# A decoder kernel's linear attention: side work of a head moved behind the next projected tile

## The chip, the cores and the metric

The kernel runs on one core of a Trainium2 chip. The metric is the device time of one execution in microseconds (us); lower is better.

## What is computed

Two decoder layers on an input of 4 sequences of 256 tokens, 256 wide (1024 tokens, eight tiles of 128). The change touches only the first block, a linear attention with 16 heads of 128, in chunks of 64 tokens:

```
q, k, v = hs @ q_w.T + q_b, hs @ k_w.T + k_b, hs @ v_w.T + v_b      # (B, L, 16, 128)
beta    = softplus(hs @ b_w.T + b_b)
qn, kn  = l2norm(q / sqrt(128)), l2norm(k / sqrt(128))
attn    = einsum(qn, kn) inside each chunk of 64, times a mask (causal, decaying)
out     = einsum(attn * mask, beta * v) * silu(hs @ og_w.T)
x       = x + out @ o_w.T + o_b
```

Behind it come a cross attention, a low-rank feed-forward block, a softmax attention, a latent cross attention and a mixture of experts. They are the same in both kernels.

## The kernel before, in words

Each engine has its own instruction stream, written out by hand; semaphores order the engines among each other, and an engine does its stream strictly in order. A head `h` is eight steps, one for each tile `t` of 128 tokens. The loops over heads run two heads a round (`j` is the head's parity; buffers for values, gates and weights exist twice). Head 0 and head 1 stand ahead of the loop, and ScalarE's last two heads behind it.

TensorE, `head` (L1801): each step is `project_tile` (L1745), six matmuls of 128x512 that make query, key, value and output gate of a tile in one of three PSUM banks. The operands are split into a high and a low part, hence three products for each half of the depth. Between the projections stands side work. `turn_queries(h, n)` (L1760), called turn n in this text, transposes query and key of tiles 2n and 2n+1 into the one bank `TQ`; it waits for the copy of the turn before out of that bank, and for both tiles' bias adds. `scores` (L1770) is 16 matmuls for the head before, `values` (L1783) 8 for each half of the tiles, `turn_head` (L1794) transposes the gated output of the head before that. Turns 0, 1 and 2 belong to the head that is being projected; turn 3, scores and values to the head before it.

VectorE, `head_rows` (L919): `take_tile` (L900) waits for ScalarE's tanh of the tile, adds the biases to query and key (L911) and to values (L912), and makes the gate (L915). `norms_of` (L864) reads the sums of squares of the head before, `scale_of` (L869, four small operations on 128x16 and 128x8 values, L872 to L877) finishes the inverse norms, `mask_scores` (L880) applies mask and scale to four tiles of scores, and `gate_out` (L889) multiplies four tiles of output by norm and gate.

ScalarE, `head_columns` (L1394): tanh of the gate columns (L1400), `squares` of the tile before (L1372), `columns` (L1382), which copies a turn out of the bank `TQ` (L1385), `weights_hi` (L1351), which rounds the next head's weights (L1356), and `head_out` (L1387), which copies the transposed output of two heads ago.

GpSimd runs two instructions a head: `norm_power` (L668, the power -1/2 of the sums, L671) and `weights_lo` (L646, the low part `W_lo` of the next head's weights, L649, as soon as `weights_hi` is done). SyncE's queue waits for `W_lo` before it loads the weights of the head after (L596, L597).

A PSUM bank of a projection is free for tile `t + 3` once VectorE has read tile `t`. `tq_ok` counts the copies of turns, `qkv_ok` the tiles whose biases are added, `gated_ok` the gate groups, `outT_ok` the output copies.

Of the kernel before, what the change touches and what calls it, by code (L numbers as in the profile page):

```python
# [20 lines left out]
H0, D0, CHUNK = 16, 128, 64  # L21
# [181 lines left out]
def decoder(nc, a, out):  # L203
    with ExitStack() as kept:
# [596 lines left out]
        def _(v):  # L801
# [62 lines left out]
            def norms_of(g, j):  # L864

                v.wait_ge(sq_ok, NT * g + NT)
                nc.vector.tensor_scalar(norm[:, 0, :], sumsq[:, j].rearrange("p n t -> p (n t)"), NORM_FLOOR, None, ALU.max).then_inc(ss_read, 1)  # L867

            def scale_of(g):  # L869

                v.wait_ge(ss_pow, g + 1)
                link(nc.vector.scalar_tensor_tensor(out=norm[:, 2, :], in0=norm[:, 1, :], scalar=-0.5,  # L872
                                                    in1=norm[:, 1, :], op0=ALU.mult, op1=ALU.mult))
                link(nc.vector.tensor_tensor(norm[:, 2, :], norm[:, 2, :], norm[:, 0, :], ALU.mult))
                link(nc.vector.scalar_tensor_tensor(out=norm[:, 3, :], in0=norm[:, 2, :], scalar=1.5,
                                                    in1=norm[:, 1, :], op0=ALU.add, op1=ALU.mult))
                link(nc.vector.tensor_tensor(norm[:, 3, NT:2 * NT], norm[:, 3, NT:2 * NT],  # L877
                                             beta[:, :, ds(g, 1)].rearrange("p t o -> p (t o)"), ALU.mult))

            def mask_scores(g, n):  # L880

                v.wait_ge(sc_mm, 2 * g + n + 1)
                for t in range(4 * n, 4 * n + 4):
                    ins = nc.vector.scalar_tensor_tensor(out=attn[:, t, :], in0=SC[n][:, t % 4, :],
                                                         scalar=norm[:, 3, NT + t:NT + t + 1], in1=mask[:, :],
                                                         op0=ALU.mult, op1=ALU.mult)
                ins.then_inc(masked, 1)

            def gate_out(g, j, n, after):  # L889

                if after and n == 0:
                    v.wait_ge(tr_mm, 2 * g)
                v.wait_ge(pv_mm, 2 * g + n + 1)
                for t in range(4 * n, 4 * n + 4):
                    ins = nc.vector.scalar_tensor_tensor(out=gated[:, t, :], in0=OV[n][:, t % 4, :],
                                                         scalar=norm[:, 3, t:t + 1], in1=gate[:, j, t, :],
                                                         op0=ALU.mult, op1=ALU.mult)
                ins.then_inc(gated_ok, 1)

            def take_tile(h, j, t, after, bias_after):  # L900

                if t == 0:
                    v.wait_ge(ld_b[j], 16 * bias_after + 16)
                    if after > 1:
                        v.wait_ge(gated_ok, 2 * h - 2)
                if after or t >= 4:
                    v.wait_ge(tq_mm, 4 * h + (t - 4) // 2 + 1)
                    v.wait_ge(sq_ok, NT * h + t - 3)

                v.wait_ge(tanh_done, NT * h + t + 1)  # L910
                nc.vector.tensor_tensor(qk_tok[:, t % 4, :], PJ[t % 3][:, 0:2 * D0], qkv_b[:, j, 0:2 * D0], ALU.add)  # L911
                nc.vector.tensor_tensor(v_tok[:, j, t, :], PJ[t % 3][:, 2 * D0:3 * D0], qkv_b[:, j, 2 * D0:3 * D0],  # L912
                                        ALU.add).then_inc(qkv_ok, 1)

                nc.vector.scalar_tensor_tensor(out=gate[:, j, t, :], in0=tanh_g[:, t % 2], scalar=1.0,  # L915
                                               in1=PJ[t % 3][:, 3 * D0:4 * D0], op0=ALU.add,
                                               op1=ALU.mult).then_inc(pj_read, 1)

            def head_rows(h, j, after, pairs):  # L919

                for t in range(NT):
                    take_tile(h, j, t, after, pairs)
                    if after and t == 0:
                        norms_of(h - 1, 1 - j)
                    if after and t == 2:
                        scale_of(h - 1)
                        mask_scores(h - 1, 0)
                    if after and t == 3:
                        mask_scores(h - 1, 1)
                    if after and t in (6, 7):  # L930
                        gate_out(h - 1, 1 - j, t - 6, after > 1)

            head_rows(0, 0, 0, 0)


# [272 lines left out]
            for s in range(STEPS):  # L1208
                row_max(s)
                if s % 2 == 0:  # L1210
                    n = (s + 4) // 2
# [5 lines left out]
                else:  # L1217
                    n = (s + 5) // 2
# [126 lines left out]
        def _(act):  # L1345
# [5 lines left out]
            def weights_hi(h, j, after, src=w_new):  # L1351

                act.wait_ge(ld_w, 16 * h + 16)
                if after:
                    act.wait_ge(pj_mm, NT * h - NT)
                nc.scalar.copy(W_hi[:, j].rearrange("p k c -> p (k c)"), src).then_inc(w_hi, 1)  # L1356
# [15 lines left out]
            def squares(h, j, t, after):  # L1372

                if after or t:
                    act.wait_ge(sq_ok, NT * h + t)
                act.wait_ge(qkv_ok, NT * h + t + 1)
                for n in range(2):
                    ins = nc.scalar.activation(sq_out[:, n, :], qk_tok[:, t % 4, n * D0:n * D0 + D0], ACT.Square,  # L1378
                                               accum_out=sumsq[:, j, n, t:t + 1])
                ins.then_inc(sq_ok, 1)  # L1380

            def columns(h, n):  # L1382

                act.wait_ge(tq_mm, 4 * h + n + 1)
                nc.scalar.copy(qkT[:, :, n * S:n * S + S], TQ).then_inc(tq_ok, 1)  # L1385
# [8 lines left out]
            def head_columns(h, j, after, more):  # L1394

                for t in range(NT):
                    act.wait_ge(pj_mm, NT * h + t + 1)
                    if after or t >= 2:
                        act.wait_ge(pj_read, NT * h + t - 1)
                    nc.scalar.activation(tanh_g[:, t % 2], PJ[t % 3][:, 3 * D0:4 * D0], ACT.Tanh,  # L1400
                                         scale=0.5).then_inc(tanh_done, 1)
                    if t:
                        squares(h, j, t - 1, after)
                    if t in (3, 5, 7):
                        columns(h, (t - 3) // 2)
                    if after and t == 0:
                        columns(h - 1, 3)
                    if more and t == 1:
                        weights_hi(h + 1, 1 - j, after)
                    if after > 1 and t == 4:  # L1410
                        head_out(h - 2)
                squares(h, j, NT - 1, after)

# [13 lines left out]
                    head_columns(2 * i + j, j, 2, True)  # L1427
            head_columns(H0 - 2, 0, 2, True)
            head_columns(H0 - 1, 1, 2, False)
            columns(H0 - 1, 3)  # L1430
            head_out(H0 - 2)
            head_out(H0 - 1)

# [282 lines left out]
        def _(pe):  # L1716
# [66 lines left out]
            def values(g, j, n, after):  # L1783

                if after:
                    pe.wait_ge(outT_ok, 2 * g + n - 1)
                else:
                    pe.wait_ge(bt_abs, 1)
                pe.wait_ge(masked, 2 * g + n + 1)
                for t in range(4 * n, 4 * n + 4):  # L1790
                    ins = mm(OV[n][:, t % 4, :], attn[:, t, :], v_tok[:, j, t, :], start=True, stop=True)  # L1791
                ins.then_inc(pv_mm, 1)

            def turn_head(g, n):  # L1794

                pe.wait_ge(gated_ok, 2 * g + n + 1)
                for t in range(4 * n, 4 * n + 4):
                    ins = nc.tensor.transpose(OV[n][:, t % 4, :], gated[:, t, :], ident[:, :])
                ins.then_inc(tr_mm, 1)

            def head(h, j, after):  # L1801

                for t in range(NT):
                    project_tile(h, j, t, after)
                    if after:
                        if t == 0:
                            turn_queries(h - 1, 3, after)
                        if t == 1:
                            scores(h - 1, after > 1)
                        if t in (5, 6):  # L1810
                            values(h - 1, 1 - j, t - 5, after > 1)
                        if t in (2, 3) and after > 1:
                            turn_head(h - 2, t - 2)
                    if t in (2, 4, 6):
                        turn_queries(h, t // 2 - 1, after)

            pe.wait_ge(consts, 1)
# [538 lines left out]
```

## Time and profile before

| what | value |
|---|---|
| runs | 984.75, 986.8, 986.9 us (median 986.8) |
| the profiled execution | 985.93 us, of which the span of instructions 984.1 us |
| granted TensorE clock, mean | 0.98 of full speed |
| TensorE matmul busy | 920.6 us (94%), 5572 instructions |
| VectorE busy | 630.6 us (64%) |
| ScalarE busy | 517.9 us (53%) |
| GpSimd busy | 406.9 us (41%) |

All times in the profile count from the start of the span. The linear attention lies between 23 and 337 us: head 0 from 23.2, head 1 from 47.3, heads 2 to 14 from 67.5 (18.4 each), head 15 from 306.7, the last projection ends near 324.5, and the output projection follows at 336.97. A matmul's row lasts from its issue until its result is written, so rows of neighbouring matmuls overlap; the distance between starts says what one costs. A timeline row with `x4` stands for four instructions in a run. The text in brackets is the idle time ahead of an instruction and whose instruction ended it; a gap that is covered by the tail of the matmul before it has no bracket and shows in the starts alone.

### The profile page before, as it was taken

Reading aid. Unit: us, or ns where it says so; the run is one execution under the profiler, and the core shown is the slowest. Engines: PE = TensorE matmul, PEld = TensorE weight load, DVE = VectorE, ACT = ScalarE, POOL = GpSimd, SP = SyncE. Lnnn points to the kernel's source line nnn. Section 1 sums busy time; section 2 is a strip of 40 time slices with the busy share of each in tenths; the row PEclk is TensorE's granted clock in tenths of the full one; section 3 lists DMA queues with packets and bytes.
Section 4 is the critical chain, followed back from the end, with each engine's and each line's share of the span. In section 5 each row is a group of like instructions: output and inputs, shape, how many; then the busy total and the mean of one; then the engine's idle time right before and its main releaser. Section 6 shows DMA issues by size and latency. Waiting matters only on the chain.

```text
span 984.1 us, 17193 instructions
## 1 busy us (share of the span) xinstructions
PE 920.6 (94%) x5572; PEld 740.1 (75%) x5572; DVE 630.6 (64%) x1723; ACT 517.9 (53%) x1746; POOL 406.9 (41%) x353
## 2 busy tenths in 40 slices
PE   5899999999999899999799998699999999889998
PEld 3777887887888788878666665477777767779998
DVE  6566666667666427543266676676667663489997
ACT  3465565565565202223477886166666664345664
POOL 4333233233232101000245577466666653346664
PEclk9899999999999999979999999899999999979999
DMA  5301011011010500331000000000020110000000
GB/s 135 122 30 52 29 37 51 29 37 51 29 38 0 200 1 1 148 131 33 1 1 1 1 1 1 1 1 1 1 86 2 43 44 1 1 1 12 12 6 15
DMA packets 12280, 34.14 MB, mean 35 GB/s; under 512 B 2680, under 2 KB 7800, under 8 KB 11200
## 3 DMA queue, kind: packets, MB, share of 16 engines
q1 hardware_dynamic: 12224, 33.42, 9.8%
q8 instruction: 32, 0.52, 0.2%
q14 instruction: 24, 0.20, 0.1%
HBM read 32.36 MB, written 1.05 MB: 34 GB/s over the span
## 4 chain that ended last, share of the span: by engine, by line
PE 73%; DVE 15%; ACT 6%; POOL 3%; issue 3%; DVEq 0%; DMA 0%; ACTq 0%; POOLq 0%
PE bank L1756 11%; PE bank L2249 6%; PE bank L2155 6%; PE bank L1869 6%; PE bank L2190 4%; PE bank L2311 3%; PE bank L1779 3%; PE bank L1767 3%; PE bank L2214 3%; PE bank L2225 3%; PE bank L2203 3%; PE bank L1791 3%; PE bank L2235 2%; POOL work L714 2%; PE bank L1990 2%
## 5 line engine op out<-in xcount | busy, mean ns | idle before, releaser
L671 POOL TENSOR_TENSOR norm<-norm,half 128x16 f32<-128x16 f32 x16 | 46.4, 2901 | 214.4 <-DVE norm L867 214.4
L911 DVE TENSOR_TENSOR work<-bank,work 128x256 f32<-128x256 f32 x128 | 54.1, 423 | 95.4 <-ACT work L1400 86.8
L1756 PE MATMUL bank<-W_hi,H_hi 128*128 128x512 f32 x256 | 111.7, 436 | 0.8 <-issue 0.8
L1756 PE MATMUL bank<-W_hi,H_lo 128*128 128x512 f32 x256 | 102.4, 400 | 0.0
L1756 PE MATMUL bank<-W_lo,H_hi 128*128 128x512 f32 x256 | 101.8, 398 | 0.0
L1400 ACT ACTIVATE work<-bank 128x128 f32<-128x128 f32 x128 | 35.5, 277 | 116.9 <-PE bank L1756 116.8
L752 POOL TENSOR_TENSOR work<-work,l_rc 128x512 f32<-128x512 f32 x64 | 65.2, 1039 | 67.2 <-DVE l_rc L1189 67.2
L782 POOL TENSOR_TENSOR U_lo<-big,U_hi 128x256 fp32r<-128x256 f32 x96 | 70.2, 752 | 37.6 <-ACT U_hi L1669 37.6
L1624 ACT ACTIVATE work<-bank,l_nm 128x256 f32<-128x256 f32 x128 | 59.2, 475 | 49.5 <-DVE l_nm L1183 49.2
L714 POOL TENSOR_TENSOR work<-work,a_rc 128x512 f32<-128x512 f32 x64 | 65.3, 1042 | 47.0 <-DVE a_rc L1122 46.7
L1378 ACT ACTIVATE sq_out<-work 128x128 f32<-128x128 f32 x256 | 76.4, 303 | 9.0 <-DVE work L912 8.9
L643 POOL TENSOR_TENSOR ln_r<-ln_var,half 128x2 f32<-128x2 f32 x24 | 16.8, 698 | 145.6 <-DVE ln_var L817 145.4
L1183 DVE TENSOR_REDUCE l_nm<-bank 128x2 f32<-128x512 f32 x64 | 41.2, 686 | 47.4 <-PE bank L2203 47.4
L1580 ACT ACTIVATE work<-bank,a_nm 128x256 f32<-128x256 f32 x128 | 60.2, 502 | 6.9 <-DVE a_nm L1118 6.6
L1118 DVE TENSOR_REDUCE a_nm<-bank 128x2 f32<-128x512 f32 x64 | 43.2, 676 | 29.6 <-PE bank L2100 29.3
L1869 PE MATMUL bank<-o_w,big 128*128 128x256 f32 x256 | 57.7, 381 | 0.8 <-ACT big L1391 0.8
L1756 PEld LDWEIGHTS bank<-W_hi,H_lo 128*128 128x128 f32 x256 | 49.1, 192 | 11.4
L2249 PE MATMUL bank<-E_hi,U_hi 128*128 (+1 forms) x192 | 55.8, 291 | 1.6 <-DVE work L1293 1.2
L1767 PE MATMUL bank<-ident,work 128*128 128x128 f32 x256 | 40.5, 281 | 15.8 <-DVE work L912 12.5
L1756 PEld LDWEIGHTS bank<-W_hi,H_hi 128*128 128x128 f32 x256 | 49.5, 193 | 7.7 <-issue 1.2
L2249 PE MATMUL bank<-E_lo,U_hi 128*128 (+1 forms) x192 | 55.2, 287 | 0.0
L2249 PE MATMUL bank<-E_hi,U_lo 128*128 (+1 forms) x192 | 55.0, 287 | 0.0
(237 smaller groups left out, 2604.4 us busy)
## 6 DMA issues: line engine op xcount, KB each, us to landing
HN<-in_w_head SPq DMA_DIRECT2D x15, 512.0 KB, 3.2
work<-in_qkv_b SPq DMA_DIRECT2D x16, 192.0 KB, 3.0
o_w<-in_o_w SPq DMA_DIRECT2D x1, 2048.0 KB, 7.9
big<-in_wq SPq DMA_DIRECT2D x1, 2048.0 KB, 12.1
o_w<-in_wo_T SPq DMA_DIRECT2D x1, 2048.0 KB, 16.9
big<-in_e_gu SPq DMA_DIRECT2D x1, 2048.0 KB, 7.3
work<-in_wkc SPq DMA_DIRECT2D x1, 1536.0 KB, 8.6
big<-in_qr_T SPq DMA_DIRECT2D x1, 1536.0 KB, 6.7
```

The source lines that it names most:

```text
L714: nc.gpsimd.tensor_tensor(a_p[:, n % 6], a_p[:, n % 6], a_rc[:, n % 6, :].unsqueeze(2).broadcast_to([P, TB, S]), ALU.mult).then_inc(ap_ok, 1)
L752: nc.gpsimd.tensor_tensor(l_p[:, n], l_p[:, n], l_rc[:, n, :].unsqueeze(2).broadcast_to([P, TB, S]), ALU.mult).then_inc(lp_ok, 1)
L782: ins = nc.gpsimd.tensor_tensor(U_lo[:, u % 2, k], unit_weights(u)[:, k], U_hi[:, u % 2, k].bitcast(F32), ALU.subtract)
L911: nc.vector.tensor_tensor(qk_tok[:, t % 4, :], PJ[t % 3][:, 0:2 * D0], qkv_b[:, j, 0:2 * D0], ALU.add)
L1378: ins = nc.scalar.activation(sq_out[:, n, :], qk_tok[:, t % 4, n * D0:n * D0 + D0], ACT.Square, accum_out=sumsq[:, j, n, t:t + 1])
L1580: ins = nc.scalar.activation(a_p[:, n % 6, t, :], AS[n % 4][:, t, :], ACT.Exp, bias=a_nm[:, n % 6, t:t + 1], accum_out=a_sum[:, n % 6, t:t ...
L1624: ins = nc.scalar.activation(l_p[:, n, t, :], LS[j][:, t, :], ACT.Exp, bias=l_nm[:, n, t:t + 1], accum_out=l_sum[:, n, t:t + 1])
L1756: ins = mm(PJ[t % 3][:, :], x_part[:, k, cols], w_part[:, j, k, :], start=(k == 0 and m == 0), stop=(k == KT - 1 and m == 2))
L1767: ins = nc.tensor.transpose(TQ[:, c, t * P:t * P + P], qk_tok[:, (2 * n + t) % 4, c * D0:c * D0 + D0], ident[:, :])
L1869: ins = mm(bank[t % 2][:, 0:D], outT[:, h, t * P:t * P + P], o_w[:, h, :], start=(h == 0), stop=(h == H0 - 1))
L2155: ins = mm(LQ[i % 2][:, :], a_part[:, p % 2, k, o * P:o * P + P], x_part[:, k, 512 * c:512 * c + 512], start=(k == 0 and m == 0), stop=(k ...
L2249: ins = mm(EG[u % 2][:, gu, :], w_part[:, u % 2, k, gu, :], x_part[:, k, ds(b * S, S)], start=(k == 0 and m == 0), stop=(k == KT - 1 and m ...
```

## The change

In the three streams the side work of a head is moved behind a later tile; the reads and writes of each piece stay as they are. On TensorE turn 3 and scores of the head before move from tiles 0 and 1 to 1 and 2, `turn_head` from 2 and 3 to 3 and 4, `values` from 5 and 6 to 6 and 7, and turns 0 to 2 from tiles 2, 4, 6 to 3, 5, 7. On ScalarE the copies of turns 0 and 1 move from steps 3 and 5 to 4 and 6, that of turn 2 from step 7 to step 0 of the next head, that of turn 3 from step 0 to 1, `weights_hi` from 1 to 2 and `head_out` from 4 to 5. On VectorE the masks move from steps 2 and 3 to 3 and 4, and both gate groups stand at step 7 (before: at 6 and 7); `norms_of` (step 0) and `scale_of` (step 2) stay. What stands behind the last head follows from it: the copy of turn 2 is done there too. The second stage (the order of the blocks behind the linear attention) is the same in both kernels.

```
--- before.py
+++ after.py
@@ -924,11 +924,13 @@
                         norms_of(h - 1, 1 - j)
                     if after and t == 2:
                         scale_of(h - 1)
+                    if after and t == 3:
                         mask_scores(h - 1, 0)
-                    if after and t == 3:
+                    if after and t == 4:
                         mask_scores(h - 1, 1)
-                    if after and t in (6, 7):
-                        gate_out(h - 1, 1 - j, t - 6, after > 1)
+                    if after and t == 7:
+                        for n in range(2):
+                            gate_out(h - 1, 1 - j, n, after > 1)
 
             head_rows(0, 0, 0, 0)
 
@@ -1401,13 +1403,15 @@
                                          scale=0.5).then_inc(tanh_done, 1)
                     if t:
                         squares(h, j, t - 1, after)
-                    if t in (3, 5, 7):
-                        columns(h, (t - 3) // 2)
+                    if t in (4, 6):
+                        columns(h, (t - 4) // 2)
                     if after and t == 0:
+                        columns(h - 1, 2)
+                    if after and t == 1:
                         columns(h - 1, 3)
-                    if more and t == 1:
+                    if more and t == 2:
                         weights_hi(h + 1, 1 - j, after)
-                    if after > 1 and t == 4:
+                    if after > 1 and t == 5:
                         head_out(h - 2)
                 squares(h, j, NT - 1, after)
 
@@ -1427,7 +1431,8 @@
                     head_columns(2 * i + j, j, 2, True)
             head_columns(H0 - 2, 0, 2, True)
             head_columns(H0 - 1, 1, 2, False)
-            columns(H0 - 1, 3)
+            for n in (2, 3):
+                columns(H0 - 1, n)
             head_out(H0 - 2)
             head_out(H0 - 1)
 
@@ -1803,15 +1808,15 @@
                 for t in range(NT):
                     project_tile(h, j, t, after)
                     if after:
-                        if t == 0:
+                        if t == 1:
                             turn_queries(h - 1, 3, after)
-                        if t == 1:
+                        if t == 2:
                             scores(h - 1, after > 1)
-                        if t in (5, 6):
-                            values(h - 1, 1 - j, t - 5, after > 1)
-                        if t in (2, 3) and after > 1:
-                            turn_head(h - 2, t - 2)
-                    if t in (2, 4, 6):
+                        if t in (6, 7):
+                            values(h - 1, 1 - j, t - 6, after > 1)
+                        if t in (3, 4) and after > 1:
+                            turn_head(h - 2, t - 3)
+                    if t in (3, 5, 7):
                         turn_queries(h, t // 2 - 1, after)
 
             pe.wait_ge(consts, 1)
```

## Rows read from the trace of the kernel before

**Rows 1.** Waits of TensorE, 78 to 324 us: total us, times, longest.

```profile
PE bank L1767 <- DVE work L912: 7.4, 13, 0.7
```

**Rows 2.** Busy time by stretch, heads 2 to 14; columns as the heading row says.

```profile
core 0: us, PE busy (x) PEld busy (x) DVE busy (x) ACT busy (x) POOL busy (x), PEclk, DMA share, GB/s
...
67.50:306.70 239.20, 230.15 (x1354) 193.39 (x1353) 157.51 (x585) 140.49 (x611) 68.29 (x26) 1.00 0.12 37
...
```

**Rows 3.** TensorE timeline, heads 1, 10 and 15: start, us, instruction, [idle before].

```profile
...
60.80 0.63 PE L1767 MATMUL bank<-ident,work 128*128 128x128 f32 x4 [1.70 <-DVE work L912]
...
214.80 0.40 PE L1756 MATMUL bank<-W_hi,H_hi 128*128 128x512 f32 x1
...
215.96 0.39 PE L1756 MATMUL bank<-W_hi,H_lo 128*128 128x512 f32 x1
216.47 0.65 PE L1767 MATMUL bank<-ident,work 128*128 128x128 f32 x4
216.88 0.47 PE L1756 MATMUL bank<-W_hi,H_hi 128*128 128x512 f32 x1
...
218.35 1.95 PE L1779 MATMUL bank<-work 128*128 128x128 f32 x16
220.05 0.48 PE L1756 MATMUL bank<-W_hi,H_hi 128*128 128x512 f32 x1
...
225.37 0.40 PE L1756 MATMUL bank<-W_hi,H_lo 128*128 128x512 f32 x1
226.34 0.66 PE L1767 MATMUL bank<-ident,work 128*128 128x128 f32 x4 [0.57 <-DVE work L912]
...
230.49 1.05 PE L1791 MATMUL bank<-work 128*128 128x128 f32 x8
231.38 0.60 PE L1767 MATMUL bank<-ident,work 128*128 128x128 f32 x4
231.74 0.48 PE L1756 MATMUL bank<-W_hi,H_hi 128*128 128x512 f32 x1
...
233.21 0.39 PE L1756 MATMUL bank<-W_hi,H_hi 128*128 128x512 f32 x1
...
317.30 0.40 PE L1756 MATMUL bank<-W_hi,H_lo 128*128 128x512 f32 x1
317.53 0.60 PE L1767 MATMUL bank<-ident,work 128*128 128x128 f32 x4
...
```

**Rows 4.** VectorE timeline, heads 10 and 15.

```profile
...
215.31 0.42 DVE L911 TENSOR_TENSOR work<-bank,work 128x256 f32<-128x256 f32 x1 [0.86 <-ACT work L1400]
215.65 0.28 DVE L912 TENSOR_TENSOR work<-bank,work 128x128 f32<-128x128 f32 x1
...
216.05 1.12 DVE L895 SCALAR_TENSOR_TENSOR HN<-bank,norm,work 128x128 f32<-128x128 f32 x4
217.48 0.42 DVE L911 TENSOR_TENSOR work<-bank,work 128x256 f32<-128x256 f32 x1 [0.31 <-DVE HN L895]
...
218.21 0.17 DVE L867 TENSOR_SCALAR norm<-sumsq 128x16 f32<-128x16 f32 x1
...
222.75 0.99 DVE L872 SCALAR_TENSOR_TENSOR norm<-norm 128x16 f32<-128x16 f32 x1
...
224.63 1.13 DVE L884 SCALAR_TENSOR_TENSOR work<-bank,norm,mask 128x128 f32<-128x128 f32 x4
...
314.68 0.17 DVE L872 SCALAR_TENSOR_TENSOR norm<-norm 128x16 f32<-128x16 f32 x1
...
```

**Rows 5.** ScalarE timeline, head 10.

```profile
...
215.00 0.28 ACT L1400 ACTIVATE work<-bank 128x128 f32<-128x128 f32 x1 [1.85 <-PE bank L1756]
...
215.76 0.58 ACT L1385 COPY work<-bank 128x512 f32<-128x512 f32 x1
...
219.31 1.03 ACT L1356 CAST W_hi<-HN 128x1024 fp32r<-128x1024 f32 x1
...
```

**Rows 6.** GpSimd timeline, head 10.

```profile
...
218.46 2.90 POOL L671 TENSOR_TENSOR norm<-norm,half 128x16 f32<-128x16 f32 x1 [13.10 <-DVE norm L867]
221.33 2.39 POOL L649 TENSOR_TENSOR W_lo<-HN,W_hi 128x1024 fp32r<-128x1024 f32 x1
```

## The prediction

> **What bounds the kernel now.** I read the waits of TensorE over the linear-attention heads first, then the busy time by stretch, then TensorE's timeline over one head, and then what VectorE, ScalarE and GpSimd do around each gap. In the stretch that holds heads 2 to 14, TensorE is busy 230.15 of 239.20 us at a granted clock of 1.00, that is its 2.4 GHz level, while VectorE (157.51) and ScalarE (140.49) have a third or more of the time free [rows 2]. So TensorE's instruction order sets the pace, and what can be gained is the time in which it issues nothing. The waits name one line for that: the query/key transposes of L1767 wait 13 times on the bias add of L912, 7.4 us in all [rows 1].
>
> Take one head. Its period is 233.21 - 214.80 = 18.41 us [rows 3]. Projection matmuls start 0.23 us apart; after the last of tile 4 at 225.37 the second transposes (turn 1) should start at 225.60 but start at 226.34: 0.74 lost. In head 15 the same place has no gap: 317.30, then 317.53 [rows 3]. The last of tile 0 starts at 215.96, and the transposes of the head before (turn 3) at 216.47, not 216.19: 0.28 lost. After either wait the transposes hold the next projection 0.41 us (216.47 to 216.88) and not 0.36 (231.38 to 231.74): 0.05 each time. In all 0.74 + 0.28 + 0.10 = 1.12 us a head.
>
> The causes differ. **Gap at turn 1**: it needs tile 3's query and key. VectorE does tile 2, then the four small operations of scale_of and the first mask, then tile 3. The first of the four (L872) takes 0.99 us in this head, from 222.75, and 0.17 in head 15 at 314.68 [rows 4]. GpSimd's W_lo subtraction runs 221.33 to 223.72 here [rows 6]; L872 ends at 223.74, just behind it. Head 15 has no W_lo. So L872 is held for the rest of W_lo, and that is the gap. **Gap at turn 3**: it needs ScalarE's copy of turn 2 out of the bank the two share. That copy runs 215.76 to 216.34, behind tanh (215.00) and squares [rows 5], and the transposes start 0.13 later. Only one projection lies between.
>
> **The change, part by part.** No instruction is added or removed; each keeps its size. All prices below are positions, in us from the start of the projection of tile 7 in the new order, with nothing waiting.
>
> TensorE: a projection takes 1.47 after another kind of work (216.88 to 218.35), 1.38 after a projection, scores 1.70, values 0.89, a turn 0.36 [rows 3]. So: tile 7 at 0, second values 1.47, turn 2 at 2.36, tile 0 at 2.72, tile 1 at 4.19, turn 3 at 5.57, tile 2 at 5.93, scores 7.40, tile 3 at 9.10. From the end of scores to turn 1 the instructions are as many as now, one tile renamed: 225.60 - 220.05 = 5.55, so turn 1 at 14.65. The period without waits is 18.41 - 1.12 = 17.29.
>
> Turn 3 and its cover: tanh comes 0.20 after a projection's issue ends (215.00 against 214.80 [rows 3, 5]). The copy of turn 2 now stands in the next head behind tanh 0, with no squares ahead: tanh 0 at 4.39, copy at about 4.57, end 5.15, TensorE free to go at 5.28. Turn 3 stands at 5.57: the wait goes, margin 0.29.
>
> Both gates at tile 7: VectorE's first add comes 0.31 behind tanh, its second is done 0.62 later, the gates start 0.74 after the first add and each group takes 1.04 to 1.12; the next tile's add comes 0.31 behind the last [rows 4]. So tile 7's add at 1.98, gates 2.72 to 4.9 (the second needs the values issued by 2.36, so it doesn't wait), tile 0's add at 5.2, its value add done at 5.82. Behind the gates are queued tile 0's squares, then the copy of turn 3, then scores: tanh 1 at 5.77, squares at 5.95, copy 6.53 to 7.11 (tanh to copy is 0.76 and the copy 0.58 [rows 5]), TensorE free at 7.24 against 7.40. Margin 0.16, so I cost it at nothing; if that cover goes, every 0.1 is 1.4 us over 14 heads.
>
> W_lo and scale_of: norms_of follows tile 0's add by 0.73, at 5.93, and GpSimd's power (2.90) ends at about 9.1 [rows 4, 6]; scale_of starts then. The weight cast moves behind squares 1: tanh 2 at 7.60, cast 8.36 to 9.39 (1.03 [rows 5]), so W_lo runs about 9.47 to 11.86. That is still on scale_of, and now with its whole 2.39 us. From the end of W_lo to what follows scale_of is 224.63 - 223.72 = 0.91 us if L872 itself is held [rows 4, 6]; tile 3's add then starts at 12.77, its squares at 13.49, the copy of turn 0 ends at 14.65, TensorE may go at 14.78: 0.13 after 14.65, and 0.05 for the restart. If the first two of the four slip in ahead of W_lo, 0.4 is saved and there is no wait. So a new wait of 0 to 0.18 a head; I take 0.05, since L872's start at 9.1 lies ahead of 9.47.
>
> Here a rule speaks against the change. The Trainium skill, "SBUF — State Buffer", section "Who interferes with whom", says that a VectorE instruction with two SBUF inputs and a GpSimd instruction that reads SBUF exclude each other, whoever issues first keeping the port pair for its whole instruction. The 0.99 against 0.17 [rows 4] agrees. By it alone the whole of W_lo is paid on VectorE, and the first rival below is the case.
>
> Masks one tile later: values wait for them a tile later too, and they were never waited for [rows 1]; head_out and values keep their distance (about 0.15 by my positions). The weights' DMA on SP's queue is issued after W_lo: later by the same 1.5 us or so, but the cast that needs it is a whole head (17 us) on, and the projection that needs W_lo comes at 2.72 + 17.29 = 20.0, 8 us after 11.86. GpSimd runs nothing else in a head. All of that: nothing.
>
> Ends: head 0 has no gates or masks, but its turn 0 waits for tile 1's value add, while tile 3, now ahead of it, needs only that tile 0 is read; on VectorE that is 0.62 earlier (add to end of value add [rows 4]), of which I count 0.4, an estimate. Head 1 has a gap of its own, 1.70 idle before turn 1 [rows 3], some 1.9 with the restart; of that I let half a copy come back (0.58 / 2, an estimate), as turn 3 of head 0 now waits for a copy that ScalarE, after the work between the two heads, starts later than TensorE could use it: 1.6 net. After the last projection the tail has one more gate group ahead of norms_of (+1.04), but second values and a turn (0.89 + 0.36) lie behind that projection and not before it: -0.2.
>
> Sum: heads 2 to 14, 13 x 1.12 = 14.6; head 15 the turn-3 gap alone, 0.33; head 0 0.4; head 1 1.6; tail 0.2; against it 14 x 0.05 = 0.7. Gain 16.4 us. The profiled execution took 985.93, so 969.5 there; the median of the runs shown is 986.8, 0.9 above it, so 970.4 to 970.5 on that scale.
>
> **Rivals.**
> First, the lock costs more: W_lo catches L872 itself in each head, turn 1 waits 0.18, a further 13 x 0.13 = 1.7 off, or, with 0.1 more from the same queue, 3: about 973. For it: L872 was held by a W_lo already under way [rows 4, 6]; against: W_lo starts after scale_of this time. Chance 0.15.
> Second, both thin margins (scores 0.16, turn 1) are short by 0.3, since each rests on a chain VectorE, ScalarE, TensorE with three hand-overs of about 0.1: 14 x 0.6 = 8.4 off, gain 8, about 978.5. Against it: with the turn-3 gap the same hand-overs gave 0.13 as used. Chance 0.10.
> Third, no change: the time stays lost and only its name moves, to copies on ScalarE; it needs 1 us a head of new waits. Chance 0.03.
> Fourth, slower: the place is tile 0's add behind two gate groups. If it came 2.2 us later than 5.2 (two more groups' time, as when the gates wait for the second values), scores would wait 2.2 - 0.16 = 2.0 a head, against 1.12 saved: 14 x 0.9 = 13 us slower, about 999. It decides from 1.3 us on. Against it: the values are issued 0.36 before the first gate even starts. Chance 0.04.
> The forecast keeps 0.68.
>
> **Numbers.** A measurement of this kernel can tell about 0.3% (3.0 us) from no change. Faster: 0.68 + 0.15 + 0.10 = 0.93; same 0.03; slower 0.04. The forecast itself spans the bounds of 0 and 0.18 a head and 1 us either way at heads 0 and 1: 968 to 972. The range goes down to 967.5 and up to 978, so that it holds the first rival and most of the second.
>
> **What would show it.** Right: period near 17.3 in heads 2 to 14; no wait of L1767 on L912 there; L874 to L877, not L872, stretched by W_lo; turn 3 starting 0.23 after the last matmul of tile 1; no wait ahead of scores. Wrong: L1767 or L1779 waiting on the copy of L1385 in every head (second rival), or tile 0's add starting later than 5.2 us after tile 7's projection (fourth).

## The result and the profile after

| | before | after |
|---|---|---|
| median of the runs | 986.62 us (4 runs, 984.75 to 986.9) | 969.23 us (4 runs, 965.27 to 973.74) |
| profiled execution: time, span | 985.93, 984.1 us | 966.7, 964.9 us |
| first matmul of the output projection at | 336.97 us | 319.60 us |

The ratio is 0.9826, 95% interval 0.98 to 0.9852: 17.4 us faster, forecast 16.4 (970.5; range 967.5 to 978). In the changed file the lines of TensorE stand five lower (projection L1761, turns L1772, scores L1784, values L1796), those of ScalarE two lower (copy of a turn L1387).

The busy times of the page, and the stretches, with the same columns as [rows 2]; 64.40 to 289.00 is heads 2 to 14 in the new order, the last row the tail behind the last projection:

```profile
span 964.9 us, 17193 instructions
...
PE 912.2 (95%) x5572; PEld 739.6 (77%) x5572; DVE 649.3 (67%) x1723; ACT 516.5 (54%) x1746; POOL 407.4 (42%) x353
...
PEclk9999999999999999989999999899999999979999
...
```

```profile
...
core 0: us, PE busy (x) PEld busy (x) DVE busy (x) ACT busy (x) POOL busy (x), PEclk, DMA share, GB/s
64.40:289.00 224.60, 224.60 (x1354) 194.81 (x1352) 174.90 (x586) 140.01 (x611) 68.72 (x26) 1.00 0.12 40
...
305.10:319.60 14.50, 9.72 (x66) 8.36 (x64) 8.17 (x32) 4.84 (x15) 2.90 (x1) 0.88 0.74 232
...
```

In heads 2 to 14 TensorE is now busy all of the time by its rows, 224.60 of 224.60 us, at a granted clock of 1.00; the view of waits for 64 to 306 us has no line for TensorE at all, where [rows 1] had one of 7.4 us. (Busy time counts each matmul's tail, so this says that no gap is longer than a tail, not that none is left.)

TensorE over one head of the changed kernel, from the projection of tile 7 (199.94) to the next (217.23):

```profile
...
199.94 0.48 PE L1761 MATMUL bank<-W_hi,H_hi 128*128 128x512 f32 x1
...
202.30 0.60 PE L1772 MATMUL bank<-ident,work 128*128 128x128 f32 x4
...
204.12 0.40 PE L1761 MATMUL bank<-W_hi,H_hi 128*128 128x512 f32 x1
...
205.27 0.40 PE L1761 MATMUL bank<-W_hi,H_lo 128*128 128x512 f32 x1
205.51 0.60 PE L1772 MATMUL bank<-ident,work 128*128 128x128 f32 x4
...
207.34 1.95 PE L1784 MATMUL bank<-work 128*128 128x128 f32 x16
...
214.36 0.40 PE L1761 MATMUL bank<-W_hi,H_lo 128*128 128x512 f32 x1
214.60 0.60 PE L1772 MATMUL bank<-ident,work 128*128 128x128 f32 x4
...
217.23 0.47 PE L1761 MATMUL bank<-W_hi,H_hi 128*128 128x512 f32 x1
...
```

Behind 199.94 the rows stand at 2.36 (turn 2), 4.18 (tile 1's projection), 5.57 (turn 3), 7.40 (scores) and 14.66 (turn 1). The period is 17.29. Turn 3 (205.51) and turn 1 (214.60) both stand 0.24 behind the last matmul of the projection ahead of them (205.27, 214.36): nothing waits. [Rows 3] had 0.51 and 0.97 at these places.

VectorE, ScalarE and GpSimd in that head:

```profile
...
202.65 2.15 DVE L895 SCALAR_TENSOR_TENSOR HN<-bank,norm,work 128x128 f32<-128x128 f32 x8
205.12 0.42 DVE L911 TENSOR_TENSOR work<-bank,work 128x256 f32<-128x256 f32 x1 [0.31 <-DVE HN L895]
...
209.03 0.17 DVE L872 SCALAR_TENSOR_TENSOR norm<-norm 128x16 f32<-128x16 f32 x1 [0.36 <-POOL norm L671]
...
209.45 2.37 DVE L875 SCALAR_TENSOR_TENSOR norm<-norm 128x16 f32<-128x16 f32 x1
...
212.26 0.42 DVE L911 TENSOR_TENSOR work<-bank,work 128x256 f32<-128x256 f32 x1
...
```

```profile
...
206.47 0.57 ACT L1387 COPY work<-bank 128x512 f32<-128x512 f32 x1
...
212.97 0.28 ACT L1402 ACTIVATE work<-bank 128x128 f32<-128x128 f32 x1 [1.41 <-PE bank L1761]
...
213.73 0.57 ACT L1387 COPY work<-bank 128x512 f32<-128x512 f32 x1
...
```

```profile
...
206.10 2.90 POOL L671 TENSOR_TENSOR norm<-norm,half 128x16 f32<-128x16 f32 x1 [11.59 <-DVE norm L867]
209.41 2.39 POOL L649 TENSOR_TENSOR W_lo<-HN,W_hi 128x1024 fp32r<-128x1024 f32 x1 [0.41 <-ACT W_hi L1358]
...
```

Both gate groups now run in one piece of 2.15; tile 0's add follows at 205.12, 5.18 behind 199.94. W_lo runs 209.41 to 211.80, and the third of scale_of's four operations (L875), issued behind its start, takes 2.37 and ends at 211.82. The lock is paid in full, 2.37 in place of 0.17, more than before [rows 4], and VectorE's busy time rises from 630.6 to 649.3 us. TensorE does not notice: tile 3's add comes at 212.26, tanh 4 at 212.97, the copy of turn 0 from 213.73 to 214.30, turn 1 at 214.60.

### The profile page after: what moved, and what is told of

The parts are those of the page before. It is cut to its first block, busy times and chain, and to the rows that moved or that the text cites. A ratio compares the mean times of both kernels' runs of the same rounds, so it can differ in the third digit from the quotient of the medians.

```text
span 964.9 us, 17193 instructions
## 1 busy us (share of the span) xinstructions
PE 912.2 (95%) x5572; PEld 739.6 (77%) x5572; DVE 649.3 (67%) x1723; ACT 516.5 (54%) x1746; POOL 407.4 (42%) x353
## 3 DMA queue, kind: packets, MB, share of 16 engines
HBM read 32.36 MB, written 1.05 MB: 35 GB/s over the span
## 4 chain that ended last, share of the span: by engine, by line
PE 80%; DVE 10%; ACT 4%; POOL 3%; issue 1%; DMA 0%; DVEq 0%; POOLq 0%; ACTq 0%
PE bank L1761 17%; PE bank L2254 6%; PE bank L2160 6%; PE bank L1874 6%; PE bank L2195 4%; PE bank L2316 3%; PE bank L1796 3%; PE bank L2219 3%; PE bank L2230 3%; PE bank L2208 3%; PE bank L1772 3%; PE bank L1784 3%; PE bank L2240 2%; POOL work L714 2%; PE bank L1995 2%; PE bank L1896 1%
## 5 line engine op out<-in xcount | busy, mean ns | idle before, releaser
L1761 PE MATMUL bank<-W_hi,H_hi 128*128 128x512 f32 x256 | 111.4, 435 | 3.0 <-DVE work L915 2.2
L1761 PE MATMUL bank<-W_hi,H_lo 128*128 128x512 f32 x256 | 102.4, 400 | 0.0
L1761 PE MATMUL bank<-W_lo,H_hi 128*128 128x512 f32 x256 | 101.7, 397 | 0.0
L1761 PEld LDWEIGHTS bank<-W_hi,H_lo 128*128 128x128 f32 x256 | 49.0, 191 | 11.4
L1761 PEld LDWEIGHTS bank<-W_hi,H_hi 128*128 128x128 f32 x256 | 49.4, 193 | 10.4 <-DVE work L915 2.6
L1761 PEld LDWEIGHTS bank<-W_lo,H_hi 128*128 128x128 f32 x256 | 49.5, 194 | 7.0
```

What stands on the lines that cost most here:

```text
L1761: ins = mm(PJ[t % 3][:, :], x_part[:, k, cols], w_part[:, j, k, :], start=(k == 0 and m == 0), stop=(k == KT - 1 and m == 2))
```

## The experiments

Seven edits and one repeat. Each ratio is to the kernel before, measured on the same chip (e1 to e4 on one, e5 to e8 on a second). The ratio is an estimate of its own and not the quotient of the two medians; the two differ by up to 0.0013, and where that matters both times are given.

**The cast later, in the kernel before** (e1). It takes the lock off scale_of and leaves all else.

```
-                    if more and t == 1:
-                        weights_hi(h + 1, 1 - j, after)
                     if after > 1 and t == 4:
                         head_out(h - 2)
+                    if more and t == 4:
+                        weights_hi(h + 1, 1 - j, after)
```

> The kernel before with one edit: ScalarE casts the next head's weights at step 4 (behind head_out), not at step 1, so W_lo no longer lies on scale_of. Theory (W_lo holding L872 makes the gap at turn 1, ScalarE's copy the one at turn 3): L872 takes 0.17 in every head, the 0.74 + 0.05 gap at turn 1 goes from heads 2 to 14 and about 1.1 from head 1, the 0.28 gap at turn 3 stays: 10.3 + 1.1 = 11.4 us less, ratio 0.988 to 0.989. Rival (tile 3's adds are late because scale_of and the mask stand ahead of them, lock or not): the gap stays at 0.5 or more, gain under 4 us, ratio above 0.996.

0.9893 (0.9868 to 0.9917): 10.6 us by the ratio, 11.6 by the medians (975.67 against 987.29). In TensorE's timeline turn 1 comes at 218.22, 0.69 behind the row at 217.53, which is three matmuls of 0.23: no wait. Turn 3 stands as many matmuls behind the row at 208.12, was due at 208.81 and comes at 209.09: its gap of 0.28 stays.

```profile
...
208.12 0.39 PE L1756 MATMUL bank<-W_hi,H_hi 128*128 128x512 f32 x1
...
209.09 0.65 PE L1767 MATMUL bank<-ident,work 128*128 128x128 f32 x4
...
217.53 0.39 PE L1756 MATMUL bank<-W_hi,H_hi 128*128 128x512 f32 x1
...
218.22 0.60 PE L1767 MATMUL bank<-ident,work 128*128 128x128 f32 x4
...
```

The period is 17.62 (the projections of tile 7 of two neighbouring heads start at 205.96 and 223.58), 0.79 under 18.41. L872 takes its bare length in all of heads 2 to 14 (count, then ns of the shortest, the median and the longest):

```profile
...
L872 DVE SCALAR_TENSOR_TENSOR norm<-norm x13: 165/169/169, 74.5 to 285.9; 128x16 f32<-128x16 f32 x13
...
```

The edit also takes the cast off ScalarE's step 1, but that isn't what helps: tile 2's add stands 3.66 behind scores here (214.63 - 210.97) and 3.67 before (222.02 - 218.35), and only from L872 to the first mask is the way shorter, 1.04 (215.37 to 216.41) in place of 1.88 (222.75 to 224.63). The lock is the cause of the gap at turn 1; the order "scale_of, mask, tile 3" alone, without it, makes none.

**The copy of turn 2 first, in the kernel before** (e2).

```
+                    if t == 7:
+                        columns(h, 2)
                     if t:
                         squares(h, j, t - 1, after)
-                    if t in (3, 5, 7):
+                    if t in (3, 5):
                         columns(h, (t - 3) // 2)
```

> The kernel before with one edit: at step 7 ScalarE copies turn 2 ahead of the squares of tile 6, not behind them. Theory: the copy ends 0.58 earlier, turn 3 starts 0.23 behind the last matmul of tile 0 in heads 2 to 15, the gap at turn 1 stays as it is: 14 x 0.33 = 4.6 us less, ratio 0.995 to 0.996. Rival (turn 3 waits for the bias add of tile 7, not for the copy): no change, ratio 0.999 to 1.001.

0.9997 (0.998 to 1.0015): no change, and the 4.6 us expected don't come, though the gap is gone. That is the rival's time but not its cause: turn 3 did wait for the copy. TensorE's timeline (turn 3 at 214.71, turn 1 at 224.85) and L872 in VectorE's:

```profile
...
214.01 0.39 PE L1758 MATMUL bank<-W_hi,H_hi 128*128 128x512 f32 x1
...
214.71 0.60 PE L1769 MATMUL bank<-ident,work 128*128 128x128 f32 x4
...
224.85 0.66 PE L1769 MATMUL bank<-ident,work 128*128 128x128 f32 x4 [0.89 <-DVE work L912]
...
```

```profile
...
220.96 1.31 DVE L872 SCALAR_TENSOR_TENSOR norm<-norm 128x16 f32<-128x16 f32 x1
...
```

Turn 3 now follows at once, and turn 1 waits 0.89 where it waited 0.57 [rows 3]; the view of waits has 12.7 us at L1769, of which 1.1 lies behind the last projection, where [rows 1] has 7.4 (the two files' lines differ by two). L872 is held 1.31 where it was 0.99 [rows 4]. The power and W_lo are started by tile 0's add and take the same time, so TensorE, 0.33 earlier behind turn 3, waits that much longer at turn 1. The two gaps lay side by side, not in a row: this one alone is worth nothing.

**Both edits in the kernel before** (e3), TensorE's order untouched.

> The kernel before with both edits of the two runs before this one, and TensorE's order untouched. Theory (the two waits are all that the change removes; moving TensorE's side work is not needed for it): 11.4 + 4.6 = 16 us less, period of a head near 17.3, ratio 0.983 to 0.985, the same as the changed kernel within 0.3%. Rival (the longer distance to each consumer is what helps): at most half of it, ratio above 0.990.

0.9854 (0.9828 to 0.988): 14.4 us by the ratio, 15.6 by the medians (971.74 against 987.29). The ratio is just above the 0.985 expected and 0.0028 above the changed kernel's, and the two intervals overlap. From one head's scores to the next 17.29 (the second row is cut at the end of the window asked for):

```profile
...
207.93 1.95 PE L1781 MATMUL bank<-work 128*128 128x128 f32 x16
...
225.22 1.05 PE L1781 MATMUL bank<-work 128*128 128x128 f32 x8
```

So two edits on ScalarE alone give the same period as the whole change. The new order of TensorE's side work isn't needed for the speed of a head; it is another way of giving both waits slack. Whether it is worth something in the first and last heads is not settled: the output projection starts at 321.00 here and at 319.60 in the changed kernel, but at 320.75 when the changed kernel runs again (e5).

**The cast one step later still, in the changed kernel** (e4).

```
-                    if more and t == 2:
+                    if more and t == 3:
                         weights_hi(h + 1, 1 - j, after)
```

> The changed kernel with the cast of the next head's weights at step 3 in place of step 2, so that W_lo runs behind scale_of. Theory (in the changed kernel the lock is wholly hidden: TensorE could go 0.18 before it does at turn 1): L875 takes 0.17 in place of 2.37, VectorE's busy time falls by about 30 us, the time stays within 0.2% of the changed kernel's (0.9826). Rival (the lock still costs a part of each head): 0.1 us a head or more, 1.4 us and up faster, with the period of a head below 17.28.

0.9827 (0.98 to 0.9854): as the changed kernel's 0.9826. VectorE's busy time falls to 620.7 us (from 649.3) and L875 to its bare length (view of that line, 20 to 310 us, which leaves out head 15):

```profile
...
L875 DVE SCALAR_TENSOR_TENSOR norm<-norm x15: 174/175/176, 54.5 to 295.9; 128x16 f32<-128x16 f32 x15
...
```

The lock of 2.2 us a head was hidden. **The changed kernel again** (e5), on the second chip, as the measure for the runs after it:

> The changed kernel once more, beside the runs that follow. Theory: period of a head 17.28 us, no wait of TensorE in heads 2 to 14, ratio to the kernel before 0.980 to 0.985; single times differ by the granted clock (0.977 to 0.988 so far) in both kernels alike. Rival (part of the gain was chance in the clock of the first runs): ratio 0.985 or more with the same period.

0.9841 (0.9817 to 0.9864), 970.46. It lies within the interval of the first measurement; the rival (0.985 or more) is not excluded by it, but the trace of this run has no wait in heads 2 to 14 either.

**W_lo twice, in the changed kernel** (e6). The second writes the same values; file lines stand five lower from there on.

```
+                    pool.wait_ge(w_hi, 2 * i + j + 1)
+                    nc.gpsimd.tensor_tensor(W_lo[:, j].rearrange("p k c -> p (k c)"), w_new,
+                                            W_hi[:, j].bitcast(F32).rearrange("p k c -> p (k c)"), ALU.subtract).then_inc(w_dup, 1)
+                    pool.wait_ge(w_dup, 2 * i + j - 1)
                     weights_lo(2 * i + j, j, w_new)
```

> The changed kernel with GpSimd's W_lo subtraction done twice in a row for heads 2 to 15 (the second writes the same values), so that VectorE is locked out of scale_of for 2.39 us more. Theory (lock, then tile 3's adds, its squares, the copy of turn 0, turn 1, with 0.18 us to spare as it is): L875 and L877 are held one after the other, turn 1 waits 2.2 us in heads 1 to 14, period 19.5, 14 x 2.25 = 31 us longer than the changed kernel, about 1000, ratio 1.012 to 1.016. Rival (the cover is wider, one tile more of slack at turn 1 as the distance in tiles suggests): under 1 us a head, ratio below 1.0.

1.0088 (1.006 to 1.0115), 995.43: 25 us over the changed kernel (e5), the side of the theory, but less than the 31 expected, and under its range of 1.012 to 1.016. VectorE in one head (scale_of's first, third and fourth operation, tile 3's add), GpSimd's two subtractions, and TensorE's turn 1:

```profile
...
206.60 0.18 DVE L877 SCALAR_TENSOR_TENSOR norm<-norm 128x16 f32<-128x16 f32 x1 [0.36 <-POOL norm L672]
...
207.02 2.38 DVE L880 SCALAR_TENSOR_TENSOR norm<-norm 128x16 f32<-128x16 f32 x1
209.52 2.34 DVE L882 TENSOR_TENSOR norm<-norm,beta 128x8 f32<-128x8 f32 x1
211.98 0.42 DVE L916 TENSOR_TENSOR work<-bank,work 128x256 f32<-128x256 f32 x1
...
```

```profile
...
206.97 2.39 POOL L679 TENSOR_TENSOR W_lo<-HN,W_hi 128x1024 fp32r<-128x1024 f32 x1 [0.41 <-ACT W_hi L1363]
209.44 2.39 POOL L650 TENSOR_TENSOR W_lo<-HN,W_hi 128x1024 fp32r<-128x1024 f32 x1
...
```

```profile
...
213.99 0.65 PE L1777 MATMUL bank<-ident,work 128*128 128x128 f32 x4 [1.65 <-ACT work L1392]
...
```

The third and the fourth operation are held in turn, 2.38 and 2.34, as expected, and turn 1 waits for the copy. But the wait comes to 1.82 a head and not 2.2: the last matmul of its projection starts at 211.94, so turn 1 was due at 212.17 and came at 213.99. Tile 3's add is 7.07 behind scores here (211.98 - 204.91) and 4.92 in the changed kernel (212.26 - 207.34): 2.15 later, not 2.39. And the changed kernel has slack in two places, 0.17 ahead of turn 1 (copy's end 214.30, the hand-over of 0.13, turn at 214.60) and 0.17 more ahead of the squares of tile 3, which there wait for tanh 4 and not for the value add (they start 0.54 behind that add there, 212.60 to 213.14, and 0.37 here, 212.32 to 212.69). 2.15 - 0.34 = 1.81.

**The cast back at step 1, in the changed kernel** (e7).

```
-                    if more and t == 2:
+                    if more and t == 1:
                         weights_hi(h + 1, 1 - j, after)
```

> The changed kernel with the cast of the weights back at step 1, where it was before the change. Theory (W_lo then starts when the power ends, within 0.1 us of L872's start, and holds L872 in place of L875 until about the same time): no wait comes back at turn 1, period 17.28 to 17.4, time within 0.3% of the changed kernel's. Rival (moving the cast is what removed the gap at turn 1): the gap of 0.7 returns, 10 us slower, ratio 0.992 to 0.993.

0.9841 (0.9815 to 0.9866), the same as e5. L872 is the one that is held, 2.35, and turn 1 (216.41) still comes 7.26 behind scores (209.15), as in the changed kernel (214.60 - 207.34):

```profile
...
210.84 2.35 DVE L872 SCALAR_TENSOR_TENSOR norm<-norm 128x16 f32<-128x16 f32 x1
...
```

```profile
...
209.15 1.95 PE L1784 MATMUL bank<-work 128*128 128x128 f32 x16
...
216.41 0.60 PE L1772 MATMUL bank<-ident,work 128*128 128x128 f32 x4
...
```

So the later cast isn't what closes the gap at turn 1 in the changed kernel, although it does so alone in the kernel before (e1). The traces show two other differences. From tile 0's add to tile 3's add VectorE took 8.19 before (217.48 [rows 4] to the row below) and takes 7.14 in the changed kernel (205.12 to 212.26), since a mask of 1.04 now stands behind tile 3's add. And turn 1 was due 8.12 behind tile 0's add (225.60 - 217.48) and is due 9.48 behind it now (214.60 - 205.12). No run moved one of the two alone.

```profile
...
225.67 0.42 DVE L911 TENSOR_TENSOR work<-bank,work 128x256 f32<-128x256 f32 x1
...
```

**The output bias later, in the changed kernel** (e8), with the cast at step 3 as in e4. The trace of the changed kernel has the same lock once more in head 0: TensorE's third projection ends and the fourth waits 2.21; VectorE's second copy of L859 takes 4.79, while GpSimd adds the output bias to X for 4.75 (26.27 to 31.02).

```profile
...
29.48 0.40 PE L1761 MATMUL bank<-W_hi,H_lo 128*128 128x512 f32 x1
32.09 0.50 PE L1761 MATMUL bank<-W_hi,H_hi 128*128 128x512 f32 x1 [2.21 <-DVE work L915]
...
```

```profile
...
L859 DVE COPY work<-lat x2: 1389/3090/4791, 25.2 to 26.5; 128x512 f32<-128x512 f32 x2
...
```

```
-            pool.wait_ge(ln_h, B)
-            pool.wait_ge(ld_1, 16 * 4)
-            nc.gpsimd.tensor_tensor(X[:, :, :], X[:, :, :], ob_row[:, :].unsqueeze(1).broadcast_to([P, NT, D]),
-                                    ALU.add).then_inc(x_bias, 1)
...
             weights_lo(1, 1, w_new)
+            pool.wait_ge(ln_h, B)
+            pool.wait_ge(ld_1, 16 * 4)
+            nc.gpsimd.tensor_tensor(X[:, :, :], X[:, :, :], ob_row[:, :].unsqueeze(1).broadcast_to([P, NT, D]),
+                                    ALU.add).then_inc(x_bias, 1)
```

> The changed kernel with the cast at step 3 and, in head 0, GpSimd's addition of the output bias to X (4.7 us) behind the W_lo of head 1. Theory (that addition holds VectorE's copy of L859 for 4.8 us by the same lock, and TensorE's 2.2 us wait ahead of tile 3 in head 0 is that copy's): the second copy takes under 1 us, the wait on L915 goes, the output projection starts 2 to 3 us earlier than in the changed kernel (319.6), ratio 0.002 to 0.003 below the changed kernel's. Rival (the wait is tile 0's own chain, not the copy): L859 shortens, the wait stays.

0.9809 (0.9787 to 0.9831), 967.42, the lowest median of all: 3.0 us under e5 beside it, a difference that the two intervals alone don't settle. The trace does for the cause: the second copy takes 0.41 (4.79 in the changed kernel; the longest of the line is now the first, 1.38), and the wait on L915 is gone, so the rival fails. It is worth less than expected. The output projection starts at 317.55, 2.05 before the changed kernel's 319.60, but only 1.22 before that of e4 (318.77), which has the same cast. Up to the projection of tile 7 of head 15 the gain is 1.25 against e4 and 1.16 against the changed kernel (303.64); the rest lies behind it, where the two programs are the same. The copies of L859 in this run, then the start of that projection in e4 and in this run:

```profile
...
L859 DVE COPY work<-lat x2: 414/898/1383, 25.3 to 26.6; 128x512 f32<-128x512 f32 x2
...
```

```profile
...
303.73 0.48 PE L1761 MATMUL bank<-W_hi,H_hi 128*128 128x512 f32 x1
...
302.48 0.47 PE L1761 MATMUL bank<-W_hi,H_hi 128*128 128x512 f32 x1
...
```

## Why the prediction was right

**The period of a head.** Forecast 17.29 without waits, measured 17.29. The positions given for TensorE within the head all lie within 0.01 us. From the projection of tile 7 in head 1 (66.16 before, 61.68 after) to that in head 15 (322.88, 303.64) 14.76 us are saved, against 14.6 + 0.33 - 0.7 = 14.2 in the sum. Heads 2 to 14 alone take 224.60 in place of 239.20 [rows 2], 14.6 less, as the 13 x 1.12 said.

**The cause of the gap at turn 1**, W_lo holding L872: shown by e1 (gone with the lock, 0.79 a head) and e6 (with more lock turn 1 waits again). In the changed kernel two of the four operations slip in ahead of W_lo, the second of the two cases that I had bounded, so the new wait of 0.05 a head that I took is 0. That is the first rival's end. In e7, where W_lo does hold L872 itself (it starts 0.45 earlier against scores), nothing waits either. No wait is left in heads 2 to 14, so nothing moved to the copies, as the third rival had it. The margins were near: 0.17 spare at turn 1, where this case gave 14.65 - 14.78 + 0.4 = 0.27 (tanh 4, and not the add, starts the squares of tile 3); ahead of scores the copy of turn 3 ends at 207.04, with the 0.13 of the hand-over 0.17 before 207.34 (forecast 0.16), so the second rival fell too. (Its sum was loose: 8.4 off 970.5 gives 978.9 and not 978.5, and either lies outside the range.) Tile 0's add came at 5.18 (forecast 5.2), and the fourth rival with it.

By the rule of the Trainium skill, "SBUF — State Buffer", section "Who interferes with whom", the port pair that VectorE and GpSimd share is an exclusive lock, and the order of issue decides which of them blocks. The traces agree in each case: L875 ends 0.02 behind W_lo; e6 blocks the fourth operation too by a second W_lo, and e7 moves the block to L872 by an earlier one. What didn't follow from it is a cost: the block ended ahead of what TensorE needs.

**One step was right in the sum and wrong alone.** I wrote 0.74 + 0.28 + 0.10 as if each gap had its own price. e2 shows that the gap at turn 3 alone is worth nothing, since the other grows by as much; it counts only when the lock's gap goes too (e1 to e3: 3.9 us more, by the medians and by the ratios). Nor did TensorE's order alone set the pace, as I wrote. The longer loop ran from tile 0's add over power, W_lo, L872 and tile 3's add to turn 1 and on to the next tile 0; it took 18.4 a head, where TensorE with the gap at turn 3 took 17.62 once the lock was gone (e1).

**The ends.** Heads 0 and 1 were undersized: by tile 7 of head 1 the changed kernel is 4.48 ahead, of which 1.25 is the second values and turn 2 that it has yet to do, so 3.2 against 0.4 + 1.6. TensorE's idle time ahead of one row fell from 3.43 to 2.21 in head 0 and from 1.70 [rows 3] to 0.56 in head 1, 2.4 together. Most of the other 0.8 lies in the pace of the matmuls. Behind the wait of 3.43 the kernel before starts seven projection matmuls (34.05 to 36.61) 0.43 apart, at a granted clock of 0.66 (33 to 38 us), where the changed kernel starts them 0.23 apart, at 1.00: 1.4 us. Against it, 12 matmuls of the changed kernel and 8 of the kernel before come 0.43 apart at the start of head 0: 0.8. From tile 7 of head 15 to the output projection the tail takes 15.96 (303.64 to 319.60) and not 14.09, 1.87 more, where 1.25 - 0.2 = 1.05 was expected. TensorE's timeline of the tail:

```profile
...
303.64 0.48 PE L1761 MATMUL bank<-W_hi,H_hi 128*128 128x512 f32 x1
...
307.54 0.66 PE L1772 MATMUL bank<-ident,work 128*128 128x128 f32 x4 [0.95 <-ACT work L1387]
...
313.82 2.91 PE L1796 MATMUL bank<-work 128*128 128x128 f32 x16 [2.02 <-DVE work L884]
...
319.60 5.63 PE L1874 MATMUL bank<-o_w,big 128*128 128x256 f32 x25 [0.77 <-ACT big L1393]
```

The values start behind the masks (2.02 idle, before 0.24), and the 16 matmuls take 2.91, where they took 2.14 before; scores take 2.05, where they took 3.68. The granted clock is 0.88 by the last row of the stretches and was 0.86 before (324.50 to 336.97). So the order of the work isn't shown to be at fault: in e4 and e8, whose tail is the same program, it takes 15.04 and 15.07, 0.95 and 0.98 more than before, close to the forecast, and in e5 16.41. What differs is where a low clock falls: in e4 (0.87) scores take 3.61 and the values wait only 0.40; in e8 (1.00) the values take 2.17. The errors of the heads (1.2) and of the tail (0.8) go opposite ways, and that they nearly cancel is luck. The span is 19.2 us shorter, of which 17.4 lie ahead of the output projection; the remaining 1.8 are behind it, where both kernels run the same instructions. Beside that part I can only put the clock: in the 25 us where the two differ most, 75 to 100 us behind the start of the output projection, it was 0.86 after (394.6 to 419.6) and 0.80 before (411.97 to 436.97), and 25 x 0.06 is 1.5 us, an estimate. That this is the cause isn't shown.

## What to carry to other kernels

When an in-order engine stops for another's instruction, look first at that instruction's own length: one that takes six times as long in some rounds as in others may be held by a third engine, as L872 was, and the cheapest cure may be to move what holds it (here one cast). Gaps in a loop are not to be added before it is clear whether they lie on the same cycle: a gap beside a longer cycle is worth nothing until that cycle is cut. And the spare time in front of a consumer is all the slack along its chain, not only that at its end.

## What was not expected of the hardware

Single executions of one kernel differ more than the first three suggested: the kernel before ran from 982.18 to 989.11 us on the first chip of the experiments, at mean granted clocks from 0.978 to 0.987, and the changed kernel's four from 965.27 at 0.988 to 973.74 at 0.977. The one profiled execution of the changed kernel shows heads 2 to 14 at 1.00, so what it lost in clock lies outside them; where the spread comes from was not tried.

A copy with one input and its output in SBUF (L859) was held in the same way as the small operations with two inputs: 4.79 us beside a GpSimd instruction of 4.75, and 0.41 without it (e8). VectorE's bias adds, with one input in PSUM, were not: in head 10 of the kernel before the add at 222.02 took 0.42 us, as others do [rows 4], while W_lo ran from 221.33 [rows 6]:

```profile
...
222.02 0.42 DVE L911 TENSOR_TENSOR work<-bank,work 128x256 f32<-128x256 f32 x1 [2.35 <-ACT work L1400]
...
```
